# The attention mix of a graph transformer layer in steps of one row tile instead of two

### Which function is being tuned?

```python
def gat_conv(x, src, dst, W, a_src, a_dst, b):          # three times, 4 heads of 192, 21250 edges with loops
    h = (x @ W).reshape(N, H, C)
    e = leaky_relu((h * a_src).sum(-1)[src] + (h * a_dst).sum(-1)[dst], 0.2)
    p = exp(e - segment_max(e, dst)[dst])
    alpha = p / (segment_sum(p, dst)[dst] + 1e-16)
    return segment_sum(alpha[:, :, None] * h[src], dst).reshape(N, H * C) + b

def softmax_kernel(data, proj, is_query):               # 12 heads of 64, 256 features
    dash = einsum('bhnd,md->bhnm', d ** -0.25 * data, proj)
    diag = sum(data * data, -1) * 0.5 * d ** -0.5
    m = max(dash, -1) if is_query else max(dash, (-3, -2, -1))
    return ratio * (exp(dash - diag - m) + 1e-4)

q_prime, k_prime = softmax_kernel(q, proj_mat, True), softmax_kernel(k, proj_mat, False)
context = einsum('bhnm,bhnd->bhmd', k_prime, v)
out = einsum('bhnm,bhmd,bhn->bhnd', q_prime, context, 1 / (q_prime @ k_prime.sum(-2)))
mix = out @ w_proj.T + b_proj

x = x + relu(concat(relu(gat_conv)...) @ W_out + b_out) + mix
x = x + experts(layernorm(x))                           # top 1 of 8, capacity 195
```

### What does the change do?

The mix goes on by one row tile in each step: `dash`, `k_exp`, `q_exp`, `k_sum`, `q_turn` and `q_feat` take one tile, `q_out` and `divide` still two, and there are three empty steps between pairs instead of two of the old length. The lags between the stages are counted in the new steps: exponentials 1, sums and turns 2, `q_feat` and the context 3, `q_out` 4, `divide` 5 (before, in steps of two tiles: 1, 2, 2, 3, 3 and 4). The shift of the queries (`q_shift`) is computed for each tile, not for two in one operation, so there are 60 of them and not 30. What is woven beside it has half the rate for each step: 1.1 and 0.95 for the maxima, 0.5 for the attention, and 0.6 for the counts, which had 1. In the output products a row tile is loaded four half steps ahead of its turn instead of two, and each half step lasts two ticks of the new length. The diff, with `k_sum`, `q_turn`, `q_feat`, the context and some waits of the loads left out, in which only the index and the counts waited for change:

```diff
@@ -62,7 +62,7 @@
 OUT_ROWS = 4
 PARTS = ((0, 105), (105, 195))
 
-FIRST_EDGE_RATE, EDGE_RATE = 2.2, 1.9
+COUNT_RATE, FIRST_EDGE_RATE, EDGE_RATE, ATTENTION_RATE = 0.6, 1.1, 0.95, 0.5
 
 
 def rows(t):
@@ -91,12 +91,13 @@
 
 
 
-def in_step(stages, n):
+def in_step(stages, n, ticks=1):
     for i in range(n + max(lag for lag, _ in stages)):
         for lag, stage in stages:
             if 0 <= i - lag < n:
                 yield from stage(i - lag)
-        yield None
+        for _ in range(ticks):
+            yield None
 
 
 def paced(*tracks):
@@ -226,11 +227,11 @@
 def graph_steps(done):
     while "projected" not in done:
         yield None
-    yield from in_step([(1, lambda t: [("count_turn", t)]), (0, lambda t: [("count", t)]),
-                        (1, lambda t: [("absent", t)])], NT)
+    yield from paced((in_step([(1, lambda t: [("count_turn", t)]), (0, lambda t: [("count", t)]),
+                               (1, lambda t: [("absent", t)])], NT), COUNT_RATE))
     yield "ab_in", 0
     yield from paced((edge_layer(0), FIRST_EDGE_RATE))
-    yield from paced((attention_steps(done), 1), (edge_steps(done), EDGE_RATE))
+    yield from paced((attention_steps(done), ATTENTION_RATE), (edge_steps(done), EDGE_RATE))
 
 
 def edge_layer(l):
@@ -278,35 +279,48 @@
 
 
 def mix_order():
-    return [(pair, kind, b) for pair in range(PAIRS)
-            for kind, n in (("k", SPLITS), ("q", SPLITS), ("", 2)) for b in range(n)]
+    return [(pair, kind, t) for pair in range(PAIRS)
+            for kind, n in (("k", NT), ("q", NT), ("", 3)) for t in range(n)]
 
 
 def mix_steps(done):
+
     order = mix_order()
     weights = iter(range(KD + 2))
 
     def features(n):
-        pair, kind, b = order[n]
-        if kind == "k" and b == 2 and pair + 1 < PAIRS:
+        pair, kind, t = order[n]
+        if kind == "k" and t == 5 and pair + 1 < PAIRS:
             yield "pair_in", pair + 1
         if kind:
-            yield "dash", pair, kind, b
+            yield "dash", pair, kind, t
         if pair == PAIRS - 1 and kind != "k" and "edges" in done:
             for i in itertools.islice(weights, 1):
                 yield from weight_step(0, i)
 
     def of(*names):
         def stage(n):
-            pair, kind, b = order[n]
+            pair, kind, t = order[n]
             for name, k in names:
                 if kind == k:
-                    yield name, pair, b
+                    yield name, pair, t
         return stage
 
+    def of_two(name):
+        def stage(n):
+            pair, kind, t = order[n]
+            if kind == "q" and t % 2:
+                yield name, pair, t // 2
+        return stage
+
+    def context(n):
+        pair, kind, t = order[n]
+        if kind == "k" and t == NT - 1:
+            yield "context", pair
+
     yield from in_step([(1, of(("k_exp", "k"), ("q_exp", "q"))), (2, of(("k_sum", "k"), ("q_turn", "q"))),
-                        (2, of(("q_feat", "q"))), (3, of(("context", "k"))), (4, of(("divide", "q"))), (0, features),
-                        (3, of(("q_out", "q")))], len(order))
+                        (3, of(("q_feat", "q"))), (3, context), (5, of_two("divide")), (0, features),
+                        (4, of_two("q_out"))], len(order))
     while "edges" not in done:
         yield None
     for i in weights:
@@ -344,9 +358,9 @@
     def one(name):
         return lambda i: [(name, 2 * NT * block + i)]
 
-    yield from in_step([(5, store), (0, load), (2, whole(*(("row_turn",) if block else ("row_turn", "x_in2")))),
-                        (4, whole(*(() if block else ("x_bias",)))), (4, one("row_mm")), (3, whole("row_split")),
-                        (5, one("row_add"))], 2 * NT)
+    yield from in_step([(7, store), (0, load), (4, whole(*(("row_turn",) if block else ("row_turn", "x_in2")))),
+                        (6, whole(*(() if block else ("x_bias",)))), (6, one("row_mm")), (5, whole("row_split")),
+                        (7, one("row_add"))], 2 * NT, ticks=2)
 
 
...
-            def dash(pair, kind, b):
-                parts = (keys_of if kind == "k" else queries_of)(pair)
-                if pair == 0 and kind == "k" and b == 0:
+            def dash(pair, kind, t):
+                g = dash_of(pair, kind, t)
+                if g == 0:
                     pe.wait_ge("k_max", PAIRS * NT)
                     pe.wait_ge("diag_in", 2 * PAIRS * NC)
                 pe.wait_ge(f"{kind}_in{pair % 2}", 16 * (pair // 2 + 1))
-                for u in range(2):
-                    g = dash_of(pair, kind, b) + u
-                    pe.wait_ge("mix_exp", g - 1)
-                    dash_into(3 + g % 2, parts, 2 * b + u).then_inc(sem["dash_mm"], 1)
-
-            def k_sum(pair, b):
+                pe.wait_ge("mix_exp", g - 1)
+                dash_into(3 + g % 2, (keys_of if kind == "k" else queries_of)(pair), t).then_inc(sem["dash_mm"], 1)
+
...
-            def q_exp(pair, b):
-                s = SPLITS * pair + b
-                ve.wait_ge("q_max", 3 * s)
-                for u in range(2):
-                    t, g = 2 * b + u, dash_of(pair, "q", b) + u
-                    R = rows(t)
-                    ve.wait_ge("dash_mm", g + 1)
-                    V.tensor_reduce(q_max[0:R, t, :], bank[3 + g % 2][0:R, :].rearrange("p (h m) -> p h m", h=2), AX.X,
-                                    ALU.max).then_inc(sem["q_max"], 1)
-                ve.wait_ge("q_max", 3 * s + 2)
+            def q_exp(pair, t):
+                R = rows(t)
+                g = dash_of(pair, "q", t)
+                q = NT * pair + t
                 if pair:
-                    ve.wait_ge("mix_exp", dash_of(pair - 1, "q", b) + 2)
-                for ta, tb, R in alike(2 * b, 2 * b + 2):
-                    ins = V.scalar_tensor_tensor(q_shift[0:R, ta:tb, :], q_max[0:R, ta:tb, :], -1.0,
-                                                 diag[0:R, 0, ta:tb, 2 * pair:2 * pair + 2], ALU.mult, ALU.subtract)
-                ins.then_inc(sem["q_max"], 1)
+                    ve.wait_ge("q_max", 2 * (q - NT + 1))
+                ve.wait_ge("dash_mm", g + 1)
+                V.tensor_reduce(q_max[0:R, t, :], bank[3 + g % 2][0:R, :].rearrange("p (h m) -> p h m", h=2), AX.X,
+                                ALU.max).then_inc(sem["q_max"], 1)
+                ve.wait_ge("q_max", 2 * q + 1)
+                if pair:
+                    ve.wait_ge("mix_exp", dash_of(pair - 1, "q", t) + 1)
+                V.scalar_tensor_tensor(q_shift[0:R, t, :], q_max[0:R, t, :], -1.0, diag[0:R, 0, t, 2 * pair:2 * pair + 2],
+                                       ALU.mult, ALU.subtract).then_inc(sem["q_max"], 1)
 
...
-            def exps(pair, kind, b):
+            def exps(pair, kind, t):
+                R = rows(t)
+                g = dash_of(pair, kind, t)
                 se.wait_ge("top_v", 4)
-                for u in range(2):
-                    t, g = 2 * b + u, dash_of(pair, kind, b) + u
-                    R = rows(t)
-                    if kind == "k":
-                        se.wait_ge("dash_mm", g + 1)
-                    else:
-                        se.wait_ge("q_max", 3 * (SPLITS * pair + b) + 3)
-                    se.wait_ge("feat_used", g - 3)
-                    for hh in range(2):
-                        bias = (k_shift[0:R, t, 2 * pair + hh:2 * pair + hh + 1] if kind == "k"
-                                else q_shift[0:R, t, hh:hh + 1])
-                        ins = A.activation(ef[g % 4][0:R, hh, :], bank[3 + g % 2][0:R, hh * FEATS:(hh + 1) * FEATS],
-                                           ACT.Exp, bias=bias)
-                    ins.then_inc(sem["mix_exp"], 1)
-
...
+            def exps(pair, kind, t):
+                R = rows(t)
+                g = dash_of(pair, kind, t)
                 se.wait_ge("top_v", 4)
-                for u in range(2):
-                    t, g = 2 * b + u, dash_of(pair, kind, b) + u
-                    R = rows(t)
-                    if kind == "k":
-                        se.wait_ge("dash_mm", g + 1)
-                    else:
-                        se.wait_ge("q_max", 3 * (SPLITS * pair + b) + 3)
-                    se.wait_ge("feat_used", g - 3)
-                    for hh in range(2):
-                        bias = (k_shift[0:R, t, 2 * pair + hh:2 * pair + hh + 1] if kind == "k"
-                                else q_shift[0:R, t, hh:hh + 1])
-                        ins = A.activation(ef[g % 4][0:R, hh, :], bank[3 + g % 2][0:R, hh * FEATS:(hh + 1) * FEATS],
-                                           ACT.Exp, bias=bias)
-                    ins.then_inc(sem["mix_exp"], 1)
-
-            def k_exp(pair, b):
-                exps(pair, "k", b)
-                for u in range(2):
-                    t, g = 2 * b + u, dash_of(pair, "k", b) + u
-                    e = ef[g % 4][0:rows(t), :, :]
-                    se.wait_ge("mix_exp", g + 1)
```

(39 more changed lines are left out.)

### What did one profiled run look like?

One profiled execution on the slowest core, in us unless ns is written; L12 is line 12 of the kernel. 1 busy time (PEld: TensorE's weight loads), 2 busy tenths in 40 slices (PEclk: granted clock), 3 DMA queues, 4 the chain that ended last, 5 costly groups with the idle time before them and its releaser, 6 DMA issues.

```text
span 1861.1 us, 24642 instructions
## 1 busy us (share of the span) xinstructions
PE 1600.4 (86%) x9608; PEld 1212.3 (65%) x9663; DVE 1174.0 (63%) x2493; ACT 638.4 (34%) x1254; POOL 515.5 (28%) x282
## 2 busy tenths in 40 slices
PE   3899999999997776989898779999998998855993
PEld 2456665655655554878787768888887875644661
DVE  7667643034444577898999788878767745772113
ACT  2321111122226545656564434334333312421110
POOL 1387777667720000111121122121212120002002
PEclk9999999999998778899999999999999999976996
DMA  7424544455316115213252343535213216308715
GB/s 206 135 44 113 114 90 90 70 95 110 69 43 218 35 63 172 70 65 101 89 142 72 101 152 111 171 114 165 76 56 135 66 39 219 117 8 278 226 56 191
DMA packets 197361, 208.90 MB, mean 112 GB/s; under 512 B 83040, under 2 KB 152814, under 8 KB 197244
## 3 DMA queue, kind: packets, MB, share of 16 engines
q1 hardware_dynamic: 117453, 183.36, 30.3%
q0 software_dynamic: 76416, 14.38, 6.4%
q10 hardware_dynamic: 3375, 9.59, 1.9%
HBM read 140.67 MB, written 66.22 MB: 111 GB/s over the span
## 4 chain that ended last, share of the span: by engine, by line
PE 59%; DVE 21%; DMA 6%; issue 5%; ACT 3%; POOL 3%; SPq 2%; ACTq 0%; POOLq 0%; DVEq 0%
PE bank L791 11%; PE bank L945 11%; PE bank L792 11%; PE bank L790 11%; DVE junk L1339 5%; DVE eb L1376 3%; PE bank L1106 3%; DVE eb L1385 3%; PE bank L1002 3%; PE bank L1094 3%; DVE q_max L1408 2%; PE bank L892 1%; PE bank L1017 1%; POOL node L1952 1%; PE bank L800 1%
## 5 line engine op out<-in xcount | busy, mean ns | idle before, releaser
L945 PE MATMUL bank<-hb,eb 128*128 128x193 f32 (+3 forms) x2400 | 427.6, 335 | 16.2 <-DVE eb L1385 9.2
L945 PEld LDWEIGHTS bank<-hb,eb 128*128 128x128 f32 (+3 forms) x2400 | 408.0, 193 | 27.0 <-DVE eb L1385 14.4
L1935 POOL DMA_INDIRECT table<-amount,place x170 | 344.2, 2025 | 158.6 <-DMA table<-amount,place 69.8
L1946 POOL TENSOR_TENSOR node<-node,rinv 128x960 f32<-128x960 f32 (+2 forms) x36 | 62.6, 1751 | 860.9 <-DVE rinv L1398 860.9
L1376 DVE SCALAR_TENSOR_TENSOR eb<-shift_b,as_low,shift_b 128x640 f32<-128x640 f32 (+1 forms) x240 | 233.8, 1016 | 8.2 <-DMA shift_b<-shift_rows 8.2
L1737 ACT ACTIVATE eb<-eb,asd 128x640 f32<-128x640 f32 (+1 forms) x240 | 183.6, 822 | 99.5 <-DVE eb L1376 99.5
L1385 DVE SCALAR_TENSOR_TENSOR eb<-eb,count 128x1280 f32<-128x1280 f32 (+1 forms) x120 | 200.5, 1671 | 0.0
L1339 DVE CUSTOM_DVE_ANT_0 junk<-ab,absent 128x1250 bf16<-128x1250 f32 x120 | 180.1, 1501 | 2.8
L790 PE MATMUL bank<-w_o_hi,aT_hi 128*128 128x384 bf16 (+1 forms) x480 | 159.0, 331 | 1.2 <-DVE aT_lo L1450 0.8
L792 PE MATMUL bank<-w_o_hi,aT_lo 128*128 128x384 bf16 (+1 forms) x480 | 158.7, 331 | 0.0
L791 PE MATMUL bank<-w_o_lo,aT_hi 128*128 128x384 bf16 (+1 forms) x480 | 158.6, 331 | 0.0
(11 more groups left out here) (263 smaller groups left out, 2741.3 us busy)
## 6 DMA issues: line engine op xcount, KB each, us to landing
w<-in_w SPq DMA_DIRECT2D x16, 1152.0 KB, 8.2
shift_b<-shift_rows SPq DMA_DIRECT2D x24, 625.0 KB, 6.2
h_rows<-h_row SPq DMA_DIRECT2D x27, 388.0 KB
hb<-h_rows SPq DMA_DIRECT2D x12, 873.0 KB
ar<-node_rows SPq DMA_DIRECT2D x27, 384.0 KB
qk_rows<-qk_row SPq DMA_DIRECT2D x12, 625.0 KB
ab<-as_rows SPq DMA_DIRECT2D x12, 625.0 KB, 5.0
stage<-in_W SPq DMA_DIRECT2D x18, 384.0 KB
```

The source lines that it names most:

```text
L945: ins = T.matmul(bank[w // 2][0:M, c0:c0 + GC + 1], p[0:K, u, w * P:w * P + M], hv[0:K, t, 0:GC + 1], start=opens and u == 0 and w % 2 == ...
L1935: G.indirect_dma_start(tables[i], bass.IndirectOffsetOnAxis(place[:, c:c + 1], axis=0), amount16[:, c:c + 1], None, compute_op=ALU.add).th ...
L1946: ins = G.tensor_tensor(v, v, rinv[0:R, half, ws].unsqueeze(2).broadcast_to([R, ws.stop - ws.start, GC]), ALU.mult)
```

### How fast was the old version?

| | |
|---|---|
| time, median of 3 runs | 1865.69 us (1865.01 to 1865.72) |
| the profiled execution | 1862.8 us, span 1861.1 us |
| busy: TensorE, VectorE, ScalarE, GpSimd | 1600.4, 1174.0, 638.4, 515.5 us |
| TensorE busy in the slices of 100 us from 600 to 1100 us | 75.05, 79.58, 90.17, 87.91, 81.11 us |
| VectorE busy in the same slices | 63.42, 83.14, 94.59, 95.30, 87.97 us |
| granted TensorE clock in the same slices | 0.73, 0.90, 0.97, 0.93, 0.93 |
| TensorE busy in the slices of 100 us from 1100 to 1600 us | 90.88, 98.21, 100.00, 91.98, 89.61 us |
| in the chain that ended last, 700 to 760 us: one q_shift on VectorE | 0.16 us |
| edge_max (L1339), 120 of them, mean | 1501 ns |

### Did it help?

New time over old: 0.9838, so faster.

The changed kernel takes 1836.99 us (median of 4 runs, 1834.53 to 1839.19) against 1865.7 us before, a ratio of 0.9838 (95% interval 0.9811 to 0.9864): 28.7 us less. The profiled execution took 1839.19 us, its span (first to last instruction) is 1837.4 us. The two traces lie 23.7 us apart (1861.1 to 1837.4 us), less than the medians do, so marks read from them add up to the smaller difference.

The account below looks back on a forecast made before the run. VectorE was taken to bound the mix stage next, TensorE the part after it. 33 us from the mix plus 7 from loads less 5 of shifts is 35 us, to 1831 us; range 1803 to 1858 in 8 of 10 cases.

Parts of the forecast that it names:

- half step of slack: In the mix, feature products and scaling get their inputs half a step ahead; most of TensorE's 72 us of waits goes.
- VectorE's bound: Beside the mix, 600 to 1100 us: the stage can't get shorter than 430 us, a gain of 70 us at most.
- VectorE as the next limit: Beside the mix, VectorE limits next with 424 us of work in 500; about half, 33 us, counted as gain.
- loads one full step earlier: After the mix, output products' rows loaded earlier take away perhaps 7 us of 15.6 us of TensorE's idle time on loads.
- first load of a block: After the mix, the first load of each block waits for its data, so its wait stays; no size given.
- The extra shifts: In the mix, 30 added shifts on VectorE of about 0.16 us each, some 5 us.
- The rival: In the mix, VectorE and ScalarE stall on the product just issued, eating the gain: about 1872 us; chance of slower 0.12.

Follow-up runs that it names:

- the tight wait: The changed kernel, but each feature product waits for the exponentials of the tile just before it, made in the same step: 1896.73 us, ratio 1.0154.

### Why was the prediction right in its size and wrong in several of its steps?

**Measured against forecast.** Forecast were 1831 us (1803 to 1858) and a faster kernel; measured were 1836.99 us, 28.7 us less than before where 35 were forecast.

**The main cause.** The gain has two causes of like size. With the mix's part of the change alone the kernel took 1848.6 us, 19.4 us below before; with the earlier loads alone 1853.4 us, 14.6 us below; both together give 28.7, so on top of the other the mix gives 14.1 and the loads 9.3. Of what the mix gives, nearly all (14.4 of 14.9 us between two traces with the same loads) is TensorE doing the same matmuls in less time, and not standing idle less.

**The mix: the right waits, the wrong account.** The forecast said that a half step of slack takes away most of TensorE's 72 us of waits for exponentials and for scaling, and that about half of what VectorE's work allows of it, 33 us, becomes time. The waits it named did go: 44.2 us ahead of the feature products to none, 28.2 us ahead of the output products to 1.8. That the wait for exponentials is a costly one is shown: with each feature product made to wait for the exponentials of the tile just before it, not two before as in both kernels, the kernel took 1896.7 us, 60 us more than the changed kernel and 29 more than before the change. That the half step of slack, and not the small steps as such, took the waits away is argued from the order and was not tested by itself; the rates of what is woven beside the mix and its empty steps changed with it, too. But the idle time came back as waits of 46.6 us ahead of the turns and 24.6 us ahead of the attention's sums. Over the whole kernel, with the loads alike, TensorE's idle time is 247.4 us with the old mix and 246.9 us with the new one. What fell is its busy time, 1604.9 to 1590.5 us for the same 9663 matmuls: 14.4 of the 14.9 us between those two spans. The reason that the traces bear out is the granted clock, 0.78 against 0.90 on the mean from 570 to 770 us, by an estimate 88 against 40 us at 1.2 GHz instead of 2.4. From 600 to 720 us the idle time was alike (26.8 and 28.9 us), but it came in 15 waits of 1.8 us on the mean with the old mix and in 30 of 0.8 us with the new one; the clock was 0.77 and 0.91, and 544 and 604 matmuls were done. The same 16 products took 3.67 us at one level and 1.80 at the other; the wait just ahead of them doesn't decide that alone, for with the old mix they took 3.67 us after one of 4.03 us and 3.68 after one of 0.98. The step that failed is that a gain in time comes out of idle time of TensorE, up to VectorE's bound. It left out the clock, which was 0.73 in the slice from 600 to 700 us before the change. No run moved the clock and nothing else, so its share rests on this account of busy and idle time and on the shorter matmuls (312 to 287 ns each in the output products of the mix); the tight wait repeats it with the sign turned (45.0 of 57.0 us are busy time, clock 0.50 from 620 to 670 us).

The Trainium skill, "TensorE: Matmul & The Clock Gate", section "What's actually happening", says that a monitor sets the array's clock by how busy TensorE has been, 1.2 GHz when idle and 2.4 when busy. By that rule idle time costs again in the matmuls that follow it, and this case's traces agree: 0.73 in the slice from 600 to 700 us before, 0.91 after.

**VectorE as the next limit: true in part at most.** The forecast took VectorE's 424 us of work in 500 as what bounds the stage next. With its edge maxima taken over three quarters of their columns (37.2 us of its work left out) the changed kernel took 1826.5 us, only 10.5 us less. In the trace of its slowest execution 31.3 of the 37.2 us became waits for TensorE's products. The same cut in the kernel before (37.6 us) gave 21.2 us, so VectorE counted for more there, although it stood idle 37.5 us ahead of its reciprocals, and 8.1 after the change. That the stage is held by the round of a tile through TensorE, VectorE and ScalarE, each in its own order, fits these waits but is argued, not shown. The Trainium skill, "Perfetto Trace Analysis", section "Identifying the Most-Contended Engine", takes the engine of the highest occupancy as the one to work on first. Between 800 and 1000 us that is VectorE (94.3 and 93.6 of 100 us); work taken from it did give time, but here 10.5 us for 37.2.

**Given back after the mix.** The last mix rows were stored 35.0 us earlier and the first output product started 37.5 us earlier, but the last one ended only 22.9 us earlier. Part of the gain was work put off: at the first output product 1020 of the attention's 2400 sums were done and not 1120, some 18 us of TensorE, and the last 5 of the 120 edge maxima still lay behind the last mix rows, where none did before. The change itself weaves less in, for a pair of heads took 12 old steps and takes 23 new ones, 11.5 old ones, at half the rates; how much of the 100 sums that explains is not shown. TensorE also waited 24.6 us for edge weights between 1000 and 1100 us (6.9 in the kernel before from 570 to 1130 us). The forecast didn't have this.

**The loads: undersized by half.** The forecast gave 7 us to loads one full step earlier, out of 15.6 us of waits for them, since the first load of a block would still wait for its data. With the loads alone 14.5 of these 15.6 us of waits went, and the kernel gained 14.6. The failed step is the one on the first load, whose wait fell from 7.6 to 1.1 us. It is hidden too: between it and its turn there is still as much time (issued at 1106.1 and turned at 1113.2 us before, 1112.6 and 1119.9 with the loads alone), but two more half steps of the order lie between, and TensorE fills them with the attention's sums. On top of the new mix the loads give 11.6 us (1848.6 to 1837.0), or 9.3 if each is held against its own runs of the kernel before. There the old distance cost 21.3 us of waits and the new one 5.5, so of 15.8 us less waiting only a part became time.

**The extra shifts: a miscount.** The forecast had 30 more of them at 0.16 us. There are 60 instead of 36, because the last two tiles of a pair differ in rows and already had one each: 24 more, 3.8 us instead of 5. The forecast also took the 5 us off twice, once in the 430 us of VectorE's bound and once in the sum. Its sum came near by luck in part: the mix was put too high (33 us, less 5 of shifts, against 19.4 measured alone) and the loads too low (7 against 14.6). Alone the two add up to 34.0 us, together they gave 28.7.

**The rival.** That VectorE and ScalarE would stall on a product just issued didn't decide: VectorE's waits for the feature products rose from 1.6 to 11.4 us, and those for the output products fell from 37.5 to 8.1.

### What carries over to other kernels?

For a step size, ask which result a step needs from its own step and which from the step before, and make steps small only if the buffers then let each engine work one step behind. Where the granted clock of a slice is well below 1, sort a gain into busy and idle time of TensorE over the whole kernel: shorter waits of the same sum can pay in the matmuls. Before you name an engine as the next limit, look whether it waits for the others in the same round, and take some of its work away in a run. Where other work is woven into a stage, count how much of it is done at the stage's end before you call an earlier end a gain.

### What did the runs show of the hardware?

TensorE's busy time changed by more than its idle time, for the same 9663 matmuls: by 45.0 against 12.0 us when each tile's feature products wait for the exponentials just made, and by 14.4 against 0.5 us between the old and the new mix. From the granted clocks over the whole kernel (0.923 and 0.946) the first is by an estimate 292 against 198 us at the lower level, worth at most 47 us. In the kernel with that wait TensorE was busy for 44.74 of the 50 us from 620 to 670 us, at a clock of 0.50, and did 190 matmuls; the changed kernel was busy for 40.56 us, at 0.97, and did 280. Busy time of TensorE says little about progress without the clock beside it.
